# An expert loop that starts on the rows of twelve tiles while the last four are still being dispatched

**Profiler page.** How to read it: one execution, slowest core, us unless ns; L and a number is a source line. 1 busy time by engine, 2 the same in 40 slices (tenths; PEclk the granted TensorE clock), 3 DMA queues, 4 the chain that set the end, 5 groups by cost and what they waited for, 6 DMA issues and landing times.

```text
span 531.8 us, 9471 instructions
## 1 busy us (share of the span) xinstructions
PE 457.2 (86%) x1994; PEld 318.3 (60%) x1995; DVE 224.8 (42%) x971; ACT 176.1 (33%) x429; POOL 287.7 (54%) x257
## 2 busy tenths in 40 slices
PE   4899879798799999349999999999999999999600
PEld 4355656447447655327777777777777777776400
DVE  1934687727875551013333333333333333333202
ACT  2232231222231322104444444444444444444300
POOL 1500711576877777704565556566666556656530
PEclk9999897899898999859999999999999999999955
DMA  8999411133458899535677575666656567666388
GB/s 279 339 334 366 180 41 40 63 129 118 166 146 284 284 302 357 202 89 97 99 117 110 95 119 89 108 114 113 103 98 117 96 104 115 114 97 104 41 247 246
DMA packets 86193, 83.25 MB, mean 157 GB/s; under 512 B 22329, under 2 KB 80155, under 8 KB 86172
## 3 DMA queue, kind: packets, MB, share of 16 engines
q1 hardware_dynamic: 63708, 50.49, 33.3%
q0 software_dynamic: 20160, 30.43, 30.1%
q10 hardware_dynamic: 2304, 2.10, 1.2%
HBM read 43.13 MB, written 40.90 MB: 158 GB/s over the span
## 4 chain that ended last, share of the span: by engine, by line
PE 79%; DMA 7%; DVE 5%; issue 3%; ACT 2%; POOL 2%; SPq 1%; POOLq 0%; ACTq 0%
PE bank L1446 23%; PE bank L1461 17%; PE bank L1363 8%; PE bank L1263 6%; PE bank L1439 5%; PE bank L1454 4%; PE bank L1374 4%; PE bank L1249 3%; DMA gate_up<-token_sums 2%; PE bank L1165 2%; PE bank L1336 2%; DMA token_sums<-tok_buf,dest 2%; DMA XH<-in_L_attn_x 1%; PE bank L1197 1%; PE bank L1301 1%
## 5 line engine op out<-in xcount | busy, mean ns | idle before, releaser
L588 POOL DMA_INDIRECT token_sums<-tok_buf,dest x104 | 161.4, 1552 | 118.7 <-ACT tok_buf L778 51.4
L1446 PE MATMUL bank<-gate_up,tok_buf 128*128 x416 | 141.3, 462 | 0.4 <-DVE tok_buf L1112 0.4
L1112 DVE COPY tok_buf<-bank 128x256 f32<-128x256 f32 x104 | 44.1, 424 | 187.3 <-PE bank L1439 185.4
L560 POOL DMA_INDIRECT pair_rows<-XH,rows_i x96 | 94.9, 989 | 44.3 <-issue 28.4
L1461 PE MATMUL bank<-down,tok_buf 88*128 x416 | 109.0, 384 | 0.0
L1446 PEld LDWEIGHTS bank<-gate_up,tok_buf 128*128 128x128 f32 x416 | 79.4, 191 | 29.1 <-issue 1.7
L1461 PEld LDWEIGHTS bank<-down,tok_buf 88*128 88x128 f32 x416 | 70.6, 190 | 7.6 <-issue 0.2
L778 ACT ACTIVATE tok_buf<-bank,tok_buf 128x256 f32<-128x256 f32 x104 | 49.2, 473 | 53.2 <-PE bank L1461 52.6
L763 ACT ACTIVATE tok_buf<-bank 128x176 f32<-128x176 f32 x104 | 33.0, 317 | 91.2 <-PE bank L1446 91.2
L1439 PEld LDWEIGHTS bank<-ident,tok_buf 128*128 128x128 f32 x208 | 27.4, 142 | 48.5 <-issue 24.0
L1439 PE MATMUL bank<-ident,tok_buf 128*128 128x128 f32 x208 | 41.2, 280 | 17.6 <-DMA tok_buf<-pair_rows 14.6
(11 more groups left out here) (153 smaller groups left out, 433.5 us busy)
## 6 DMA issues: line engine op xcount, KB each, us to landing
tok_buf<-pair_rows SPq DMA_DIRECT2D x104, 128.0 KB
gate_up<-in_L_ffn_gate_w SPq DMA_DIRECT2D x8, 704.0 KB, 8.2
gate_up<-in_L_ffn_up_w SPq DMA_DIRECT2D x8, 704.0 KB, 9.0
down<-in_L_ffn_down_w SPq DMA_DIRECT2D x2, 2816.0 KB
pair_rows<-sh_rows SPq DMA_DIRECT2D x1, 5120.0 KB, 18.9
XH<-in_L_attn_x SPq DMA_DIRECT2D x4, 512.0 KB, 10.1
token_sums<-sh_rows ACTq DMA_DIRECT2D x16, 128.0 KB, 6.2
gate_up<-token_sums SPq DMA_DIRECT2D x4, 512.0 KB, 5.4
```

Of the source, the lines that this page charges most:

```text
L560: nc.gpsimd.indirect_dma_start(out=pair_rows, out_offset=bass.IndirectOffsetOnAxis(ap=rows_i[:, t, k:k + 1], axis=0), in_=XH[:, t, :], in_ ...
L588: nc.gpsimd.indirect_dma_start(out=token_sums[c % 2], out_offset=bass.IndirectOffsetOnAxis(ap=dest[:, c:c + 1], axis=0), in_=yw[:, c, :], ...
L1112: V.tensor_copy(xT[:, c % 2], banks[0][:, 0:C].rearrange("p (k n) -> p k n", k=KC)).then_inc(xT_copied, 1)
L1446: last = mm(banks[1 + c % 2][:, 0:M2], xT[:, c % 2, k, :], gate_up[:, bass.ds(e * (KC * M2) + k * M2, M2)], start=k == 0, stop=k == KC - 1)
```

**Starting point.**

- median of 3 runs: 537.17 us (534.75 to 538.24)
- the profiled execution: 533.56 us
- its span, first to last instruction: 531.8 us
- mean granted clock of TensorE: 0.938 of full
- busy: PE, PEld, DVE, ACT, POOL: 457.2, 318.3, 224.8, 176.1, 287.7 us
- dispatches L560: 96, busy: 94.9 us
- gate/up matmuls L1446: 416, busy: 141.3 us
- scatters L588: 104, busy: 161.4 us

**Task.**

```python
h = layernorm(x) * (1 + cb) + sb                       # 2048 tokens x 256
scores = sigmoid(h @ w_router)                         # 2048 x 32
topk_idx = top 6 of (scores + corr_bias), within the 4 best of 8 groups
combine[t, topk_idx] = scores[t, topk_idx]
eo = silu(h @ gate_w[e]) * (h @ up_w[e]) @ down_w[e]   # for each expert e
routed = sum over e of combine[:, e] * eo
shared = silu(h @ sh_gate_w) * (h @ sh_up_w) @ sh_down_w
return x + gb * (routed + shared)
```

**Change tried.** Three things belong together.

1. **The block list has two parts.** A segment is now a pair of (part, expert), 64 in all. The first part holds for each expert the full blocks among the pairs of the first twelve tiles: `count_full_blocks`, called behind `records(1, 0)`, where `used` counts these twelve. The second part holds the rest, ceil(n/128) less that number. The scan, the comparison and the lookup run over 64 segments. The number of blocks is the same (102, of which 65 in the first part for these inputs). A column of `mapf` says 1 for a block of the first part and 2 for the second; it goes through PE's transpose (33 columns in place of one) into a third section of `map_i`.
2. **Two semaphores for the dispatches**, one for the 72 of the first twelve tiles, one for the last 24. SP waits only for the first. It raises `rows_there` to 1, and before it issues loads it waits for `rows_there` to reach the entry of the last block that it is about to load: once ahead of the loop, once a turn within.
3. **Pool** waits for the last 24 dispatches itself, behind its dispatches and ahead of everything of the loop, and raises `rows_there` to 2. All 96 dispatches stay ahead of the scatters in its stream.

```diff
+    FRONT = NT - GT
...
-        iota_e = sb("iota_e", [P, E])
+        iota_two = sb("iota_two", [P, 2 * E])
+        iota_e = iota_two[:, 0:E]
...
-        mapf = sb("mapf", [P, 5])
-        block = sb("block", [P, 3])
+        mapf = sb("mapf", [P, 34])
+        block = sb("block", [P, 5])
...
-        seg = part(4 * E).rearrange("p (a e) -> p a e", a=4)
+        seg = part(4 * 2 * E).rearrange("p (a e) -> p a e", a=4)
+        full_blocks = part(E)
...
-        map_i = down[96:97, 0:2 * MAP_W + 1].bitcast(i32)
+        map_i = down[96:97, 0:3 * MAP_W + 1].bitcast(i32)
...
-            sp.wait_ge(dispatched, 16 * NT * TOPK)
+            sp.wait_ge(dispatched[0], 16 * FRONT * TOPK)
+
+            sp.sem_inc(rows_there, 1)
+
+            def await_dispatched(block):
+                entry = 2 * MAP_W + 1 + block
+                sp.wait_ge(rows_there, sp.value_load(map_i[0:1, bass.ds(entry, 1)], min_val=1, max_val=2))
+                sp.sem_inc(sp_passed, 1)
...
             cols = load_values(sp, SP, 1, 0, 0)
+            await_dispatched(R - 1)
             for c in range(R):
                 load_rows(c, cols[c])
...
                 cols = load_values(sp, SP, 1, turn, 0)
+                if not last:
+                    await_dispatched(R * turn + 2 * R - 1)
...
+            nc.gpsimd.memset(mapf[:, :], 0.0)
...
-                        in_=XH[:, t, :], in_offset=None).then_inc(dispatched, 16)
+                        in_=XH[:, t, :], in_offset=None).then_inc(dispatched[t >= FRONT], 16)
...
             dispatch(32, NT * TOPK)
+            pool.wait_ge(dispatched[1], 16 * GT * TOPK)
+            pool.sem_inc(rows_there, 1)
...
+            blocks_of = [P, E, NT]
+
+            def count_full_blocks():
+
+                link(V.tensor_scalar(full_blocks, used[:, :], -float(P - 1), None, ALU.add))
+                link(V.tensor_tensor(more, full_blocks.unsqueeze(2).broadcast_to(blocks_of),
+                                     iota_n[:, :].unsqueeze(1).broadcast_to(blocks_of), ALU.is_gt))
+                link(V.tensor_reduce(full_blocks, more, AX.X, ALU.add))
...
             records(1, 0)
+            count_full_blocks()
             choose(1, 1)
...
-            link(V.tensor_reduce(seg[:, 0, :], more, AX.X, ALU.add))
+            link(V.tensor_reduce(seg[:, 0, E:2 * E], more, AX.X, ALU.add))
+            V.tensor_copy(seg[:, 0, 0:E], full_blocks)
+            link(V.tensor_tensor(seg[:, 0, E:2 * E], seg[:, 0, E:2 * E], full_blocks, ALU.subtract))
             link(V.memset(seg[:, 2, :], 1.0))
             link(V.tensor_tensor_scan(seg[:, 1, :], seg[:, 2, :], seg[:, 0, :], 0.0, ALU.mult, ALU.add))
             link(V.tensor_tensor(seg[:, 0, :], seg[:, 1, :], seg[:, 0, :], ALU.subtract))
+            link(V.tensor_tensor(seg[:, 0, E:2 * E], seg[:, 0, E:2 * E], full_blocks, ALU.subtract))
...
-            link(V.tensor_reduce(mapf[:, 0:1], seg[:, 2, :], AX.X, ALU.add))
-            link(V.tensor_scalar(mapf[:, 0:1], mapf[:, 0:1], float(E - 1), None, ALU.min))
-
-            link(V.tensor_scalar(seg[:, 3, :], iota_e[:, :], mapf[:, 0:1], None, ALU.is_equal))
+            link(V.tensor_reduce(block[:, 3:4], seg[:, 2, :], AX.X, ALU.add))
+            link(V.tensor_scalar(block[:, 3:4], block[:, 3:4], float(2 * E - 1), None, ALU.min))
+            link(V.tensor_scalar(block[:, 4:5], block[:, 3:4], float(E), None, ALU.is_ge))
+            V.tensor_scalar(mapf[:, 33:34], block[:, 4:5], 1.0, None, ALU.add)
+            V.scalar_tensor_tensor(out=mapf[:, 0:1], in0=block[:, 4:5], scalar=-float(E), in1=block[:, 3:4],
+                                   op0=ALU.mult, op1=ALU.add)
+
+            link(V.tensor_scalar(seg[:, 3, :], iota_two[:, :], block[:, 3:4], None, ALU.is_equal))
...
-            link(V.memset(map_i, 0))
-            link(V.tensor_copy(map_i[0:1, 2 * MAP_W:2 * MAP_W + 1], mapf[0:1, 2:3]))
+            link(V.memset(map_i, 1))
+            link(V.tensor_copy(map_i[0:1, 3 * MAP_W:3 * MAP_W + 1], mapf[0:1, 2:3]))
...
+            V.tensor_copy(map_i[0:1, 2 * MAP_W + 1:2 * MAP_W + 1 + P], ps[32:33, P:2 * P])
...
-            mm(ps[0:1, P:2 * P], mapf[:, 1:2], ident[:, :], start=True, stop=True)
+            mm(ps[0:33, P:2 * P], mapf[:, 1:34], ident[:, :], start=True, stop=True)
```

More of the change, by code:

```diff
@@ L197, in build_block @@
         divided, shares_stored = sem("x1_divided"), [sem(f"x1_shares_stored{g}") for g in range(NT // GT)]
-        sel_ready, recs_ready, dispatched = (sem(n) for n in ("chosen_ready", "rows_ready", "rows_dispatched"))
+        sel_ready, recs_ready = (sem(n) for n in ("chosen_ready", "rows_ready"))
+        dispatched = [sem(f"{n}_rows_dispatched") for n in ("front", "last")]
+        sp_passed, rows_there = sem("sync_passed_waits"), sem("rows_there")
         zeros_ready, heads_clear = sem("zeros_ready"), sem("segment_heads_clear")
@@ L362, in load_last_turn @@
         def load_last_turn(eng):
-            return 1 + eng.value_load(map_i[0:1, 2 * MAP_W:2 * MAP_W + 1], min_val=FEWEST - 1, max_val=TURNS - 2)
+            return 1 + eng.value_load(map_i[0:1, 3 * MAP_W:3 * MAP_W + 1], min_val=FEWEST - 1, max_val=TURNS - 2)
         def load_values(eng, which, section, turn, first):
@@ L522, in _ @@
                                     base=0, pattern=[[1, P]], channel_multiplier=-1).then_inc(consts, 1)
-            nc.gpsimd.iota(iota_e[:, :], [[1, E]], base=0, channel_multiplier=0,
+            nc.gpsimd.iota(iota_two[:, :], [[1, 2 * E]], base=0, channel_multiplier=0,
                            allow_small_or_imprecise_dtypes=True).then_inc(consts, 1)
@@ L1059, in _ @@
             records(1, 1)
-            shape = [P, E, NT]
-            link(V.tensor_tensor(more, used[:, :].unsqueeze(2).broadcast_to(shape),
-                                 iota_n[:, :].unsqueeze(1).broadcast_to(shape), ALU.is_gt))
-            link(V.tensor_reduce(seg[:, 0, :], more, AX.X, ALU.add))
+            link(V.tensor_tensor(more, used[:, :].unsqueeze(2).broadcast_to(blocks_of),
+                                 iota_n[:, :].unsqueeze(1).broadcast_to(blocks_of), ALU.is_gt))
+            link(V.tensor_reduce(seg[:, 0, E:2 * E], more, AX.X, ALU.add))
+            V.tensor_copy(seg[:, 0, 0:E], full_blocks)
+            link(V.tensor_tensor(seg[:, 0, E:2 * E], seg[:, 0, E:2 * E], full_blocks, ALU.subtract))
             link(V.memset(seg[:, 2, :], 1.0))
@@ L1069, in _ @@
             link(V.tensor_tensor(seg[:, 0, :], seg[:, 1, :], seg[:, 0, :], ALU.subtract))
+            link(V.tensor_tensor(seg[:, 0, E:2 * E], seg[:, 0, E:2 * E], full_blocks, ALU.subtract))
             link(V.tensor_scalar(seg[:, 2, :], seg[:, 1, :], iota_p[:, 0:1], None, ALU.is_le))
-            link(V.tensor_reduce(mapf[:, 0:1], seg[:, 2, :], AX.X, ALU.add))
-            link(V.tensor_scalar(mapf[:, 0:1], mapf[:, 0:1], float(E - 1), None, ALU.min))
-            link(V.tensor_scalar(seg[:, 3, :], iota_e[:, :], mapf[:, 0:1], None, ALU.is_equal))
+            link(V.tensor_reduce(block[:, 3:4], seg[:, 2, :], AX.X, ALU.add))
[5 more added lines that the diff above has]
+            link(V.tensor_scalar(seg[:, 3, :], iota_two[:, :], block[:, 3:4], None, ALU.is_equal))
             link(V.tensor_tensor(seg[:, 0, :], seg[:, 3, :], seg[:, 0, :], ALU.mult))
             link(V.tensor_reduce(block[:, 0:1], seg[:, 0, :], AX.X, ALU.add))
-            link(V.tensor_tensor(seg[:, 3, :], seg[:, 3, :], used[:, :], ALU.mult))
+            both = seg[:, 3, :].rearrange("p (a e) -> p a e", a=2)
+            link(V.tensor_tensor(both, both, over(used[:, :], [P, 2, E], 1), ALU.mult))
             link(V.tensor_reduce(block[:, 1:2], seg[:, 3, :], AX.X, ALU.add))
@@ L1086, in _ @@
                                         op0=ALU.mult, op1=ALU.add))
-            link(V.tensor_scalar(seg[:, 3, 0:TURNS], iota_e[:, 0:TURNS], float(R), None, ALU.mult))
-            link(V.tensor_scalar(seg[:, 3, 0:TURNS], seg[:, 3, 0:TURNS], seg[:, 1, E - 1:E], None, ALU.is_lt))
+            link(V.tensor_scalar(seg[:, 3, 0:TURNS], iota_two[:, 0:TURNS], float(R), None, ALU.mult))
+            link(V.tensor_scalar(seg[:, 3, 0:TURNS], seg[:, 3, 0:TURNS], seg[:, 1, 2 * E - 1:2 * E], None, ALU.is_lt))
             link(V.tensor_reduce(mapf[:, 2:3], seg[:, 3, 0:TURNS], AX.X, ALU.add))
```

**After the run.** Run time went down by 1.5%.

The changed kernel takes 528.89 us in the median of 4 runs (526.46 to 529.46), against 536.65 for the kernel before (534.75 to 538.24, 4 runs): 0.985 of its time, 95% interval 0.982 to 0.988. That is 7.8 us less, where 11.6 were forecast. The time lies inside the stated range of 522 to 531.5 and 3.3 above the predicted 525.6.

The account below looks back on a forecast made before the run. The kernel was taken as TensorE-bound with one hole, 218.0 to 232.6 us, behind Pool's dispatches. PE's earlier start, 10.1, plus clock, 1.5, gave 11.6 us: profiled 533.56 to 522.0, plus 3.6 carried over, 525.6; range 522 to 531.5.

Parts of the forecast that it names:

- four signs of being wrong: Late shared-row copies (well behind 218.4); clock 0.5 after 222; scatter pairs above 5 us holding ACT; first scatter behind 234.
- The moved wait, PE's start: Ahead of the loop: with dispatches off the chain, PE starts at 222.5 and not 232.6, gaining 10.1 us.
- The 2.8 for the first map read: Between PE's last wait for weights and the loop: reading the map adds 2.8 us to PE's start.
- the 0.8 for the late store: ACT's last shared-row stores, met by later weights and four row loads: 0.8 us added, bounds nothing and 4.5.
- The clock: At the loop's start: PE idles 4.5 us, the clock should stay full, gaining 1.5 us; bounds 1.5 and nothing.
- VectorE's additions: Counting, at most 1.7 us, and the map, 1.3 us longer, are hidden; SP's late weights begin 1.3 later.
- SP's wait per turn: In the loop: register load, wait and increment take at most 1.0 us a turn, covered by over 4 us: nothing.
- Pool: Ahead of the scatters: awaiting the last 24 dispatches, Pool is ready at 229.8, in time for a first scatter at 231.5.
- the 2.2 us allowed for it: Four dispatches beside loop work, 0.54 us longer each: Pool ready at 232.0 and not 229.8, the sum unchanged.
- PE late: Rival at the loop's start: store lands like the slowest, PE starts at 226.2 at half clock; gain 6.4, 530.8; chance 0.17.
- Scatters bounding: Rival in the loop: first six scatter pairs each 0.87 us too long; gain 6.4, 530.8; chance 0.10.
- Slower: Rival in the loop: the new order lengthens scatter landing, the 11.6 gone at 0.46 us more, 1% slower at 0.56; chance 0.04.

Follow-up runs that it names:

- e5: Changed kernel, but SP issues the loop's first row loads only after ACT frees the last two shared-row tiles' banks: 527.73 us, 0.985 of the kernel before.
- e6: Changed kernel with new block order and wait per turn, but SP awaits all 96 dispatches ahead of the loop: 537.96 us, 1.003 of the kernel before.
- e2: Changed kernel with PE's first map read moved ahead of its last shared-row matmuls: 524.27 us, 0.977 of the kernel before.
- e7: Changed kernel plus six unused 512-column matmuls on PE while it waits for its last bank: 526.25 us, 0.978 of the kernel before.
- e4: Changed kernel, PE waiting for banks 4 and 5 only ahead of the first down matmul writing each: 522.89 us, 0.973 of the kernel before.
- e8: Changed kernel with the split bank wait and Pool's wait for the last 24 dispatches behind its third scatter: 521.13 us, 0.971 of the kernel before.
- e10: Same kernel as e8, run again on another chip: 520.66 us, 0.970 of the kernel before.
- e3: Changed kernel plus twelve unused 512-column matmuls on PE while it waits for its last bank: 528.45 us, 0.984 of the kernel before.
- e9: Changed kernel with the edits of e8 and e2 together: 520.37 us, 0.968 of the kernel before.
- e1: The changed kernel again, unedited, for a second profile and comparison: 527.03 us, 0.982 of the kernel before.

**Why the prediction came out as it did.**

**The mechanism was right, two sizes were not.** The dispatches left the chain, PE became what holds the loop, the gate was its own waits and map read, and the loop's period stayed 2.5 us. SP's first row load went out at 210.39, where 210.5 was forecast. The time is in the range and faster by 1.5%, on the forecast side of the 1% border. But the gain is 7.8 and not 11.6, both misses below go the same way, and three of the four signs of being wrong that the prediction named came up: the last two copies at 218.79 and 219.63, a low clock after 222, and a first scatter behind 234.

**The moved wait, PE's start: 10.1 forecast, 8.9 found.** The idle time went from 14.61 to 5.73. The 2.8 for the first map read held: 220.5 to 223.35. The term that was mis-sized is the 0.8 for the late store; 2.0 was found, and that is the 1.2 that is missing. The store landed in 4.54 in place of 2.41, and the last copy came 2.0 later relative to the first. The direction was seen, with a bound of 4.5, but the value was taken near its small end, because of the 2.41, which was measured without the added loads, and with the packet-wise turns of the queues as a second reason. In e5 and e6, without the loads, the store lands in 2.8 and 3.0; with them never under 4.1. The rule of the Trainium skill (DMA: Bandwidth & Descriptors, on queues, rings and completion order), by which a DMA engine takes its queues in turn, isn't contradicted: in e2 the store issued at 213.99 landed at 219.20, ahead of two row loads issued before it, at 213.05 and 213.59, which landed at 219.37 and 219.75. But beside the loads it landed 2.1 us later than before, so taking turns was no reason to expect nothing.

**The clock: 1.5 gained forecast, 0.9 lost found. This step failed.** The prediction said that with 4.5 us of idling the clock should stay, from one fall that had come 5.1 behind PE's last work. In the changed kernel it fell 4.9 us behind PE's end, before PE began, and the idle time was 5.73 and not 4.5. But the late store is not all of it, since shorter idle times didn't keep the clock either: it fell with 4.13 us (e5) and 3.60 us (e2), each time 1.1 behind the first transpose, and with 1.31 (e7), 2.2 behind it. It stayed with 1.07 to 1.61 in e4, e8 and e10 and with none in e3 and e9. Of seven profiles with an idle time of 1.3 us or more ahead of an early start, e8 and e10 alone kept it. One fall in one trace gave no threshold, and these runs give none either (e7 against e10). The bounds given, 1.5 and nothing, missed the case that a low phase moves onto the loop's start: the third group came 7.21 behind the first transpose where it had been 6.32. At full clock it is 4.6 (e3), or 4.9 to 5.5 in e4, e8, e9 and e10. So the step was worth 0.8 to 1.7, and 0.9 was paid instead.

**The sum by these rows:** 8.9 − 0.9 = 8.0 us at the loop's start. The measured medians give 7.8, which is as near as their scatter allows. The single pair of profiles gives only 4.5 on the span, since the one after was longer by 1.6 in the loop and 2.0 at the end; e1, with 248.09 and 26.2 for these, shows that neither belongs to the change.

**VectorE's additions, right.** The map took 6.96 and not 5.82, so 1.1 for the 1.3 forecast, under PE's cover until 195.55. The counting lay ahead of 7.05 us of idling. SP's late weights began 0.7 later, at 190.67.

**SP's wait per turn, right.** The single load alone has a median of 0.276 us, where 1.0 was the bound for the load, the wait and the increment, and the loop's pace is unchanged (e6).

**Pool, right in that it wasn't the gate.** The last dispatch landed at 229.7 and Pool had its map read behind it at 230.8, where 229.8 was forecast, and its first scatter waited for the block until 234.7. Dispatches beside VectorE's loop work took 0.96, none was stretched. The shutting out over a shared port pair of which the Trainium skill speaks (SBUF — State Buffer, on the shared port pair) shows no effect on these four dispatches in the trace, and the 2.2 us allowed for it weren't needed.

**The rivals.** PE late (530.8) was the nearest to what happened: nearly half its store delay (2.0 of 4.5), and its low clock. Scatters bounding did not occur in the changed kernel (1.1 us of waits of L797 on Pool) but is the next bound, as e4 shows, by Pool's late start. Slower did not occur: blocks 3 to 64 took 2.55 us each and blocks 66 to 100 the same, and e6 bounds any cost of the order to 0.6%.

**What to carry to other kernels.**

When the wait that ends last is moved away, list everything that had been free in its shadow: the start of the loop costs bank waits, a register read of 2.7 us, a busy queue and a low clock. Here the change alone gave 0.985 and 0.982 of the kernel before; with the read moved it was 0.977 (e2), with the bank wait split 0.973 (e4), and with both and Pool's wait moved 0.968 (e9). Holding the loads back from the busy queue (e5) gained nothing that can be seen. Loads that now start early meet stores that didn't have them beside them before; expect those stores to land later than the old trace says. Treat the clock at a newly shortened gap as open, with both signs, until a run has shown it, and even then look at more than one execution.

**What the runs showed of the hardware.**

The first read of eight map entries by PE's sequencer took 2.54 to 2.91 us in all twelve profiles, where the same read within the loop has a median of 0.59 to 0.60. It isn't a matter of place: behind the waits (2.70), ahead of the last shared-row matmuls (e2, 2.89) and under them (e4, 2.57) it was as long. What makes the first one long wasn't tried.

A granted clock that stayed full through a gap of 1.31 us still fell 2.2 us into the work behind it (e7), while after a gap of 1.37 us and with the same busy time behind it it stayed (e10). After gaps of 3.60 and 4.13 us it fell 1.1 us into the work (e2, e5).

Four row loads of 128 KB in SP's queue, behind the late weights, made a 128 KB store in ACT's queue land in 4.1 to 5.2 us (nine profiles) in place of 2.4 to 3.0 (three).
